# A recommendation model on one core: initial loads over two queues, selections earlier in VectorE's order, the last tile's layers over more banks and engines

### What is the reference?

```python
e = stack([tbl_f[ids[:, f]] for f in range(39)], axis=1)           # (1024, 39, 16)
X0 = Xi = e
for W in (W0, W1):                                                 # (39*39, 128), (39*128, 128)
    z = einsum('bmd,bnd->bdmn', X0, Xi).reshape(b, d, -1)
    Xi = einsum('bdp,po->bod', z, W)
    res.append(Xi)
z = sum(concatenate(res, axis=1), axis=-1)                         # (1024, 256)
h = maximum(concatenate([z, dense_ctx], 1) @ W_top1 + b_top1, 0)   # 512
h = maximum(h @ W_top2 + b_top2, 0)                                # 256
y = h @ W_top3
```

### What does the change do?

The loads of the small tables alternate between SyncE's and ScalarE's queues. The first chunk's a is copied from ScalarE's queue. The loads of w1, wt1, wt2 and wt3 are issued behind the copies of chunk (0, 3). b's copies of a chunk are waited for in three groups, not two. On VectorE the 0/1 matrix is made at (0, 3), the selections stand at (2, 0) to (2, 2), `repeat` at (2, 3); the large-table look-ups of tile 0 signal two semaphores, and all products with the context stand behind the first 12 of them. In the last tile the previous tile's second layer and network stand earlier in the loop; behind the loop the last tile's network uses several PSUM banks, with its copies split between VectorE and ScalarE.

```diff
-CTX_EARLY = 6
+LAST_SUM_AT = {(1, 3): 4, (1, 4): 4, (1, 5): 5, (1, 6): 5, (2, 1): 5, (2, 2): 4, (2, 3): 4, (2, 4): 4, (2, 5): 4}
+LAST_H1_AT = [(3, 1), (3, 2)]
+LAST_H2_AT = [(3, 4), (3, 5)]
+LAST_Y_AT = (3, 6)
-HOT_AT = (1, 3)
-SELECT_AT = [(2, 3), (2, 4), (2, 5)]
-REPEAT_AT = (2, 6)
+HOT_AT = (0, 3)
+SELECT_AT = [(2, 0), (2, 1), (2, 2)]
+REPEAT_AT = (2, 3)
-B_GROUPS = [1, 3]
+B_GROUPS = [1, 2, 4]
+WARM_AFTER = 12
...
-            for f in range(small):
+            for f in range(0, small, 2):
                 sp.dma_start(small_table(f)[:, 0:BLOCK * DIM], tables[f].rearrange("(p h) d -> p (h d)", h=BLOCK)
                              ).then_inc(small_in, 16)
...
-            sp.dma_start(w1_sb[:, :, :], w1.rearrange("(m n) o -> n m o", n=OUT)).then_inc(top_in, 16)
-            sp.dma_start(wt1_sb[:, :, :], wt1.rearrange("(c p) h -> p c h", p=128)).then_inc(top_in, 16)
-            sp.dma_start(wt2_sb[:, :, :], wt2.rearrange("(c p) h -> p c h", p=128)).then_inc(top_in, 16)
-            sp.dma_start(wt3_sb[:, :], wt3).then_inc(top_in, 16)
...
-                for j, turned in enumerate(TURNS):
+                if c:
+                    for j, turned in enumerate(TURNS):
...
-                                 ).then_inc(b_in[q % 2][k >= B_GROUPS[1]], 16)
+                                 ).then_inc(b_in[q % 2][b_group(k)], 16)
...
             for t, q in every_chunk:
                 chunk(t, q)
+                if (t, q) == (0, 3):
+                    top_weights()
...
-            add_context(TILES - 1)
+            dve.wait_ge(g_done, CHUNKS * TILES)
+            for r in (1, 3):
+                nc.vector.tensor_copy(kept_samples(CHUNKS * TILES - 1)[:, r], summed(r)).then_inc(g_ready, 1)
...
+            for half, bank in enumerate((top_ps, acc[0])):
+                dve.wait_ge(last_h1_done, half + 1)
+                nc.vector.tensor_tensor(
+                    h1_sum[:, 2 * half:2 * half + 2, :], bank[:, 0:2 * TILE].rearrange("p (k b) -> p k b", b=TILE),
+                    ctx_h1[:, 2 * half:2 * half + 2, BATCH - TILE:], ALU.add).then_inc(last_h1_added, 1)
+            dve.wait_ge(last_h2_done, 2)
+            nc.vector.tensor_scalar(h2_sb[:, 1, :], wide[1][:, 0:TILE], bt2_sb[:, 1:2], 0.0, ALU.add, ALU.max
+                                    ).then_inc(last_h2_ready, 1)
...
+            for f in range(1, small, 2):
+                act.dma_start(small_table(f)[:, 0:BLOCK * DIM], tables[f].rearrange("(p h) d -> p (h d)", h=BLOCK)
+                              ).then_inc(small_in, 16)
...
-                if q == 3 and t >= 1:
+                if q == 3 and t + 2 < TILES:
+                    far(t + 2)
+                if t >= 1 and q == (2 if t == TILES - 1 else 3):
                     keep_z2(t - 1)
...
-            keep_context(CTX_EARLY, CTX_PARTS)
+            act.wait_ge(s_ready, 4)
+            for j, turned in enumerate(TURNS):
+                act.dma_start(a_sb[j * FIELDS:(j + 1) * FIELDS, 0, :],
+                              s_sb[turned:turned + FIELDS, 0, 0:PART, :].rearrange("r b d -> r (b d)")
+                              ).then_inc(a_in[0], 16)
+            far(1)
...
+                    if t == 0:
+                        pe.wait_ge(top_in, 64)
...
+                if last:
+                    if at in LAST_H1_AT:
+                        hidden_1(t - 1, LAST_H1_AT.index(at))
+                    if at in LAST_H2_AT:
+                        hidden_2(t - 1, LAST_H2_AT.index(at))
+                    if at == LAST_Y_AT:
+                        output(t - 1)
...
             pe.wait_ge(ctx_in, 32)
-            context_part(0, CTX_EARLY)
-            pe.wait_ge(ctx_ready, CTX_EARLY)
+            pe.wait_ge(gathered_early, 16 * WARM_AFTER)
+            context()
...
-            pe.wait_ge(top_in, 64)
             pe.wait_ge(s_ready, 4)
-            context_part(CTX_EARLY, CTX_PARTS)
...
-            hidden_1(TILES - 2, 1)
             pair_sums(CHUNKS * TILES - 1)
-            for k in range(2):
-                hidden_2(TILES - 2, k)
-            output(TILES - 2)
-            sum_x2(TILES - 1, 0, FIELDS)
+            sum_x2(t, 0, FIELDS)
...
+            for k in range(H1 // 128):
+                last_hidden_1(0, g_sb[:, u, FIELDS, :], k)
+            pe.wait_ge(top_ready, 5 * t + 2)
+            for k in range(H1 // 128):
+                last = last_hidden_1(1, z2_sb[:, :], k)
+                if k % 2:
+                    last.then_inc(last_h1_done, 1)
             for half in range(2):
-                hidden_1(TILES - 1, half)
-            for k in range(2):
-                hidden_2(TILES - 1, k)
-            output(TILES - 1)
+                pe.wait_ge(last_h1_ready, half + 1)
+                for k in range(H2 // 128):
+                    for n in (2 * half, 2 * half + 1):
+                        last = nc.tensor.matmul(wide[k][:, 0:TILE], wt2_sb[:, n, k * 128:(k + 1) * 128], h1_sb[:, n, :],
+                                                start=(n == 0), stop=(n == H1 // 128 - 1))
...
```

More of the change, by code:

```diff
@@ L192, in build @@
         mask_set = sem("mask_set")
+        gathered_early = sem("gathered_early")
         gathered = [sem("gathered_even"), sem("gathered_odd")]
@@ L198, in build @@
         a_in = [sem("a_in_even"), sem("a_in_odd")]
-        b_in = [[sem("b_early_in_even"), sem("b_later_in_even")], [sem("b_early_in_odd"), sem("b_later_in_odd")]]
+        b_in = [[sem(f"b_in_{side}_{k}") for k in range(len(B_GROUPS))] for side in ("even", "odd")]
         z_ready = sem("z_ready")
@@ L208, in build @@
         top_ready = sem("top_ready")
+        last_h1_done = sem("last_h1_done")
+        last_h1_added = sem("last_h1_added")
+        last_h1_ready = sem("last_h1_ready")
+        last_h2_done = sem("last_h2_done")
+        last_h2_ready = sem("last_h2_ready")
+        last_y_done = sem("last_y_done")
+        last_y_ready = sem("last_y_ready")
         stored = sem("stored")
@@ L220, in all_gathered, with b_group, b_group_size, kept_samples @@
         def all_gathered(t):
-            return 16 * sum(FIELDS - looked_up(k) for k in range(t % 2, t + 1, 2))
+            return 16 * (sum(FIELDS - looked_up(k) for k in range(t % 2, t + 1, 2)) - WARM_AFTER * (t % 2 == 0))
         def banks_before(t):
             return banks + HOT_BANKS * (t - 1) if t else 0
+        def b_group(k):
+            return sum(k >= first for first in B_GROUPS) - 1
+        def b_group_size(n):
+            return (B_GROUPS + [STEPS])[n + 1] - B_GROUPS[n]
+        def kept_samples(c):
+            t, q = divmod(c, CHUNKS)
+            return g_sb[:, t % 2, :, q * PART:(q + 1) * PART].rearrange("n m (g r j) -> n r g j m", r=PARTS, j=PAIR)
+        def summed(r):
+            return wide[r][:, 0:GROUPS * PAIR * EXT].rearrange("n (g j m) -> n g j m", g=GROUPS, j=PAIR)
         every_chunk = [(t, q) for t in range(TILES) for q in range(CHUNKS)]
@@ L267, in chunk @@
                 columns = slice(PART * q, PART * (q + 1))
-                for j, turned in enumerate(TURNS):
-                    sp.dma_start(a_sb[j * FIELDS:(j + 1) * FIELDS, q % 2, :],
-                                 s_sb[turned:turned + FIELDS, t % 2, columns, :].rearrange("r b d -> r (b d)")
-                                 ).then_inc(a_in[q % 2], 16)
+                if c:
+                    for j, turned in enumerate(TURNS):
+                        sp.dma_start(a_sb[j * FIELDS:(j + 1) * FIELDS, q % 2, :],
+                                     s_sb[turned:turned + FIELDS, t % 2, columns, :].rearrange("r b d -> r (b d)")
+                                     ).then_inc(a_in[q % 2], 16)
                 for k in range(1, STEPS):
@@ L274, in chunk, with top_weights @@
                                  s_sb[SHIFTS[k]:SHIFTS[k] + STACK, t % 2, columns, :].rearrange("r b d -> r (b d)")
-                                 ).then_inc(b_in[q % 2][k >= B_GROUPS[1]], 16)
+                                 ).then_inc(b_in[q % 2][b_group(k)], 16)
+            def top_weights():
+                sp.dma_start(w1_sb[:, :, :], w1.rearrange("(m n) o -> n m o", n=OUT)).then_inc(top_in, 16)
+                sp.dma_start(wt1_sb[:, :, :], wt1.rearrange("(c p) h -> p c h", p=128)).then_inc(top_in, 16)
+                sp.dma_start(wt2_sb[:, :, :], wt2.rearrange("(c p) h -> p c h", p=128)).then_inc(top_in, 16)
+                sp.dma_start(wt3_sb[:, :], wt3).then_inc(top_in, 16)
             next_hot_ids(1)
@@ L279, in _ @@
                 chunk(t, q)
+                if (t, q) == (0, 3):
+                    top_weights()
                 if q == 2 and t + 2 < TILES:
                     next_hot_ids(t + 2)
-            sp.wait_ge(top_ready, 5 * TILES + 1)
+            sp.wait_ge(last_y_ready, 1)
             sp.dma_start(out, y_sb[:, :, :].rearrange("p j b -> p (j b)")).then_inc(stored, 16)
@@ L292, in _ @@
                 for f in range(looked_up(t), FIELDS):
+                    landed = gathered_early if t == 0 and f < small + WARM_AFTER else gathered[u]
```

(97 more changed lines are left out.)

### What does the profiler show before the change?

The page is one execution under the profiler, slowest core; times in us unless marked ns, Lnnn a source line. Parts: engine busy times, 40 slices in busy tenths (PEclk is TensorE's granted clock), DMA queues, the critical chain, the costliest instruction groups (busy, mean ns, idle before and its releaser), DMA issues.

```text
span 474.9 us, 9963 instructions
## 1 busy us (share of the span) xinstructions
PE 425.2 (90%) x4162; PEld 403.6 (85%) x4162; DVE 233.0 (49%) x403; ACT 141.1 (30%) x256; POOL 236.0 (50%) x235
## 2 busy tenths in 40 slices
PE   0476894999599999999999999999999999999786
PEld 0434894998599999999999999999999999999785
DVE  0372548354834566355736583459345844453000
ACT  2022022432222423233334324332424132432201
POOL 5777777777777777777477726773000000000000
PEclk9985596899789999999999999999999999999989
DMA  6594775267516750676056714672264317440000
GB/s 171 141 281 137 221 230 137 58 202 222 166 26 219 227 173 8 202 216 207 18 161 213 217 51 124 209 221 89 81 223 143 125 50 234 151 137 1 1 0 2
DMA packets 46032, 67.60 MB, mean 142 GB/s; under 512 B 9284, under 2 KB 17216, under 8 KB 45859
## 3 DMA queue, kind: packets, MB, share of 16 engines
q1 hardware_dynamic: 38595, 65.05, 42.9%
q0 software_dynamic: 7392, 1.91, 4.2%
HBM read 13.25 MB, written 0.00 MB: 28 GB/s over the span
## 4 chain that ended last, share of the span: by engine, by line
PE 66%; DVE 8%; DMA 7%; issue 6%; SPq 5%; POOL 4%; ACT 2%; DVEq 0%
PE acc L570 32%; PE top_ps L611 13%; PE wide L599 7%; DMA b_sb<-s_sb 5%; POOL rows_sb L293 4%; PE top_ps L633 4%; PE wide L551 3%; SPq L273 3%; DVE z_sb L380 3%; SPq L269 3%; DVE block_sb L333 3%; PE xg_ps L581 2%; PE top_ps L623 1%; PE top_ps L624 1%; DMA rows_sb<-in_tbl,ids_sb 1%
## 5 line engine op out<-in xcount | busy, mean ns | idle before, releaser
L293 POOL DMA_INDIRECT rows_sb<-in_tbl,ids_sb x231 | 235.8, 1021 | 90.3 <-issue 70.4
L570 PE MATMUL acc<-w_sb,z_sb 117*128 117x128 f32 (+1 forms) x1792 | 240.6, 284 | 2.6 <-DVE z_sb L380 2.6
L570 PEld LDWEIGHTS acc<-w_sb,z_sb 117*128 117x128 f32 (+1 forms) x1792 | 222.4, 198 | 7.5 <-ACT ctx_h L457 2.6
L380 DVE TENSOR_TENSOR z_sb<-b_sb,a_sb 117x512 f32<-117x512 f32 x192 | 131.5, 692 | 151.1 <-PE acc L570 98.5
L489 ACT COPY g_sb<-wide 128x320 f32<-128x320 f32 x128 | 76.7, 752 | 78.4 <-PE wide L599 78.4
L611 PE MATMUL top_ps<-g_sb,w_sb 128*128 128x128 f32 x624 | 82.4, 277 | 0.3 <-ACT y_sb L509 0.3
L611 PEld LDWEIGHTS top_ps<-g_sb,w_sb 128*128 128x128 f32 x624 | 76.5, 194 | 0.6 <-ACT y_sb L509 0.6
L480 ACT COPY x1g_sb<-acc 128x512 f32<-128x512 f32 x32 | 18.8, 587 | 106.8 <-PE acc L570 106.8
L599 PE MATMUL wide<-xd_sb,x1g_sb 32*128 32x80 f32 x1024 | 38.0, 287 | 11.9 <-DVE block_sb L333 11.7
L599 PEld LDWEIGHTS wide<-xd_sb,x1g_sb 32*128 32x128 f32 x1024 | 33.3, 194 | 16.1 <-issue 13.0
L380 DVE TENSOR_TENSOR z_sb<-s_sb,a_sb 78x512 f32<-78x512 f32 x32 | 21.9, 686 | 24.8 <-DMA a_sb<-s_sb 15.1
(11 more groups left out here) (48 smaller groups left out, 189.5 us busy)
## 6 DMA issues: line engine op xcount, KB each, us to landing
b_sb<-s_sb SPq DMA_DIRECT2D x192, 234.0 KB
a_sb<-s_sb SPq DMA_DIRECT2D x96, 78.0 KB
hot_ids_sb<-in_hot_ids SPq DMA_DIRECT2D x7, 576.0 KB
rows_sb<-in_tbl,ids_sb POOLq DMA_INDIRECT x231
small_ids_sb<-in_small_ids SPq DMA_DIRECT2D x1, 1152.0 KB, 7.3
wt_sb<-in_wt SPq DMA_DIRECT2D x2, 512.0 KB, 9.8
rest_tables<-in_tbl SPq DMA_DIRECT2D x6, 78.1 KB
hot_tables<-in_tbl SPq DMA_DIRECT2D x5, 78.1 KB
```

The source lines that it names most:

```text
L293: nc.gpsimd.indirect_dma_start(rows_sb[:, u, f * DIM:(f + 1) * DIM], None, tables[f], bass.IndirectOffsetOnAxis(ap=ids_sb[:, t, f:f + 1], ...
L380: nc.vector.tensor_tensor(z_sb[0:rows, slot, :], shifted, a_sb[0:rows, q % 2, :], ALU.mult).then_inc(z_ready, 1)
L570: last = nc.tensor.matmul(acc[c % 2][:, g * OUT:(g + 1) * OUT], z_sb[0:rows, slot, g * 128:(g + 1) * 128], w0_sb[0:rows, s, :], start=(s = ...
```

### How long did it take before?

| | |
|---|---|
| median of 3 runs | 473.02 us (472.47 to 473.86) |
| profiled execution | 476.71 us, span 474.9 us |
| mean granted TensorE clock | 0.946 |
| PE busy | 425.2 us (90% of the span) |
| DVE busy | 233.0 us (49%) |
| ACT busy | 141.1 us (30%) |
| POOL busy | 236.0 us (50%) |
| DMA | 67.60 MB, mean 142 GB/s |
| PE's waits for a small-table selection of DVE | 11.7 us in 5 waits, the longest 6.0 |
| PE's wait for the small tables | 18.5 us, once |

### Did it help?

Faster: a run takes 2.9% less time than it did.

The changed kernel takes 459.76 us (median of 4 runs, 458.79 to 461.38) beside 473.44 us for the kernel before on the same chip: a ratio of 0.9714, 95% interval 0.9677 to 0.9751. It is faster by 13.7 us, and 0.76 us above the upper end of the forecast range. The profiled execution took 460.26 us, its span is 458.0 us.

What follows compares the result with a forecast made beforehand. TensorE was taken to bound the kernel, at 49.5 us a tile from the third tile on, with gains only before and behind. 473 - 7 (start) - 8 (tile 1) - 7 (end) = 451 us, given as 450, range 442 to 459.

Steps and rivals of the forecast that it cites:

- 7 us won at the start: Before tile 1: weights moved behind chunk (0, 3) make chunk 0 whole some 7 us earlier; 7 of 11 us kept.
- 8 in tile 1: Tile 1's stretch 119 to 128 us: 5 us of TensorE idle time and 3 us of low clock taken back.
- 7 at the end: Second last tile's layers moved into the loop save 3 us, split g copies 1, last tile's layers in halves 2 to 3.
- strongest way to a slower kernel: Moved 3.6 MB delay chunk (1, 0)'s copies 15 us, idle TensorE, slow look-ups; ends near 476 us; chance of slower 0.04.
- the look-ups of tile 1: Next limit at the start: 30 look-ups, last landing near 73 us, so tile 1's turning begins near 75, not 85.81.
- the 6.68 us at 64.13: Read as VectorE waiting 6.68 us for shifted copies, which the selections now stand ahead of.

### Why was the prediction wrong?

The kernel was forecast at 450 us, in a range of 442 to 459, as the sum of 7 us won at the start, 8 in tile 1 and 7 at the end. It took 459.76.

- **The main cause of the gain: TensorE no longer waits in tiles 0 and 1 for selections that stand on VectorE behind late copies.** Before, it waited 11.7 us for them and then ran at half the clock (0.50 granted from 80 to 85 us); after, 0.7. With VectorE's order moved in the kernel before, and of the rest only the ScalarE step that it needs, the time was 460.69 us, a gain of 13.7, the same as that of the whole change. Everything but that order took 461.07 us: there the same wait was 5.3 us, since VectorE waited 15.8 us for copies of b where it had waited 49.7. So either part takes away most of this wait. The forecast had this mechanism, and by the two traces tile 1 gave 10.3 us where 8 were put down (the lead, by which the changed kernel begins the same step earlier, grew there from 0.4 to 10.7).
- **The step that failed: that the start keeps 7 us, because with the 3.6 MB of weights gone from it chunk 0 is whole that much earlier.** Of these 7 us, 0.4 were left at tile 1's first chunk. Chunk 0's pair sums began at 61.90 us, 61.38 before. Its rows were ready only 1.4 us earlier (35.68 us), and TensorE turned them at 37.49 us, 37.37 before, because the context products now stand in front; the a copies, issued beside b's from another queue, let the first product begin at 49.46 us instead of 45.94. The weights were not what held chunk 0: with their loads put back ahead of the loop it began at 59.57 us, with them moved at 61.90, and, moved as well, at 59.26 and 60.12 in two other traces.
- **What the moved weights cost.** The lead that the selections then won in tile 0, 8.6 us, was lost again in the changed kernel's trace: with the 3.6 MB in the queue ahead of chunk (1, 0)'s copies TensorE waited 3.76 us and restarted at the lower clock (0.50 granted from 95 to 100 us), and at tile 1's chunk 0 the lead was 0.4. That was the forecast's strongest way to a slower kernel, priced at 15 us; it came, and took about 8 in this trace. By the medians, with 12 of tile 2's 30 look-ups left out so that these do not limit, the loads put back gave 454.30 us and the loads moved 460.30, a price of 6.0.
- **What the forecast missed behind that step: the next limit.** It counted the look-ups of tile 1 and not those of tile 2. With the weights put back ahead of the loop, chunk 4 began 7.7 us earlier, and yet the time was 458.52 us, because the last of GpSimd's look-ups for tile 2 landed only at 119.62 us, and TensorE waited 3.41 us for it and restarted at the lower clock (0.66 granted from 120 to 125 us). When 12 of those 30 look-ups were also left out, the time fell to 454.30 us. So two limits stand close together, and either alone hides what the other costs. The parts do not add up because each kernel keeps a wait of its own: VectorE's order alone (460.69 us) 3.3 us for tile 2's rows and the old end, everything but that order (461.07) 5.3 us for selections, both together (459.76) the copies behind the weights.
- **The end:** 7 us were put down; by the two traces it gave 5.5 (the lead grew from 11.4 us at chunk 28, the last tile's first, to 16.9). The mechanism was right, the size a little too large: 9.2 us left the end and 3.6 entered the loop's last tile. The end was not run by itself. With VectorE's order alone, and the end as before, the stretch from chunk 28 on took 59.8 us; it took 61.4 in the kernel before and 55.9 in the changed one, so the end's worth lies between 4 and 5.5 us.
- **A reading that was off:** the 6.68 us at 64.13 were taken for VectorE's waiting; they are a copy's time from issue to landing, of which VectorE waited 3.67. No term of the sum rests on it.

- **What held of the start's step:** tile 1's look-ups are a limit where the forecast put it: VectorE could repeat their rows at 75.38 us and TensorE turned them from 77.26, where 75 was said and 85.81 was the time before.

With both limits eased the time was 454.30 us, inside the range that was given, but by a kernel that leaves out 12 look-ups; what lies between that and 450 was not followed up.

### What carries over to other kernels?

When a stall is taken out of a pipeline's first rounds, ask how far ahead each feeder can be at all: count its pieces up to the round after the next (here 81 look-ups, at 119.6 us) before writing down the gain. A large load that is moved out of a busy start is paid for where it lands; look for a stretch in which the DMA engines idle and no urgent copy stands behind it in the same queue, and check first that the load was what held the start. Test parts of a change singly in both directions: here either half alone gave nearly the whole, which neither direction by itself would have shown.

### What did the runs show of the hardware that was not expected?

- A DMA issue can hold its queue for long: the issue of wt1 (512 KB) took 10.14 us on SyncE, directly behind w1 (2.5 MB), where an issue of a b copy took a median of 0.76 us.
- Splitting the 18 small tables over two queues made nothing earlier: the products that need them began at 19.84 us, 18.54 before (18.35 to 18.95 in four other traces with two queues), and the issues themselves went slower (5 tables in 5.85 us on SyncE, 8 in 5.69 before).
- A look-up's issue on GpSimd takes 0.94 us and comes every 1.25 us, but single ones took much longer at about the same place, 4.89 us at 78.64 in the changed kernel and 4.90 us at 80.00 with the weights put back. The seven traces hold 15 issues of over 2.4 us; VectorE works without a gap, mostly on products z, through each of them until 0.8 us before its end, and each ends 0.81 to 0.82 us after the end of one of VectorE's instructions. That GpSimd waits there for VectorE is likely by this, but no run tested it. All five traces with VectorE's new order have such an issue, of 3.69 to 4.90 us, between 78 and 85 us, and the two with the old order have none there: VectorE, freed from its waits, makes its products one behind the other, and tile 2's look-ups come later.
